# Differential attention on eight cores: PV matmuls two chunks behind the scores, three probability buffers, one PSUM tile per accumulator, a third accumulator in the output projection

**Profile.** The page is one execution under the profiler, slowest core; times in us unless marked ns, Lnnn a source line. Parts: engine busy times, 40 slices in busy tenths (PEclk is TensorE's granted clock), DMA queues, the critical chain, the costliest instruction groups (busy, mean ns, idle before and its releaser), DMA issues.

```text
span 3321.0 us, 44421 instructions; the slowest of 8 cores (3314.0 to 3321.0 us)
## 1 busy us (share of the span) xinstructions
PE 3005.9 (91%) x16387; PEld 1386.6 (42%) x16640; DVE 1279.4 (39%) x1521; ACT 1270.7 (38%) x1283; POOL 45.4 (1%) x85
## 2 busy tenths in 40 slices
PE   1999999999999999999999999999999998886997
PEld 1435353535353535353535353535353533432443
DVE  0122323233333333333333333333333336777576
ACT  0161616161717161717171717171717172323233
POOL 0000000000000000000000000000000000000000
PEclk9999999999999999999999999999999998997998
DMA  9666010101010101010101011111100042345333
GB/s 159 139 178 157 12 27 13 27 13 25 14 25 15 24 15 24 16 22 18 21 19 21 19 19 21 18 21 17 23 1 7 21 126 73 102 111 164 126 114 114
DMA packets 93424, 172.75 MB, mean 52 GB/s; under 512 B 68160, under 2 KB 68160, under 8 KB 86688
## 3 DMA queue, kind: packets, MB, share of 16 engines
q0 software_dynamic: 14016, 86.38, 13.2%
q1 hardware_dynamic: 79200, 83.51, 8.2%
HBM read 174.07 MB, written 50.33 MB: 68 GB/s over the span
## 4 chain that ended last, share of the span: by engine, by line
PE 83%; DVE 6%; ACT 4%; issue 3%; another core or an unknown queue 2%; DMA 1%; DVEq 0%; ACTq 0%; SPq 0%
PE pO L267 15%; PE psB L234 13%; PE psA L234 13%; PE pS L271 12%; PE psB L253 7%; PE psA L253 6%; ACT pb L289 4%; PE pffnA L684 3%; PE pffnB L684 3%; PE psA L222 3%; PE psB L222 3%; PE pattnL L478 2%; PE pattnH L478 2%; DVE st L43 1%
## 5 line engine op out<-in xcount | busy, mean ns | idle before, releaser
L289 ACT ACTIVATE pb<-psA 128x1024 bf16<-128x1024 f32 x512 | 524.6, 1025 | 1278.2 <-PE psA L253 1278.2
L271 PE MATMUL pS<-pb,ones 128*128 128x512 bf16 x2000 | 597.7, 378 | 2.5
L289 ACT ACTIVATE pb<-psB 128x1024 bf16<-128x1024 f32 x512 | 524.6, 1025 | 131.1 <-PE psB L253 131.1
L267 PE MATMUL pO<-pb,vv 128*128 128x512 bf16 x1008 | 379.7, 377 | 114.1 <-ACT pb L289 99.0
L234 PE MATMUL psB<-xTb,wq 128*128 128x512 bf16 x2000 | 460.4, 379 | 2.5
L234 PE MATMUL psA<-xTb,wq 128*128 128x512 bf16 x2000 | 457.8, 379 | 2.8 <-DVE vv L43 0.3
L43 DVE RECIPROCAL r<-sc_ 128x512 f32<-128x512 f32 x128 | 429.2, 3353 | 13.6 <-DVE r L43 0.5
L43 DVE COPY sc_<-pS 128x1024 f32<-128x1024 f32 x64 | 78.4, 1224 | 900.8 <-PE pS L271 900.8
L267 PE MATMUL pO<-pb,v 128*128 128x512 bf16 x1024 | 386.8, 378 | 3.8 <-issue 3.8
L253 PE MATMUL psB<-q,k 128*128 128x512 bf16 x1008 | 301.0, 379 | 11.7 <-DVE k L43 10.9
L267 PEld LDWEIGHTS pO<-pb,vv 128*128 128x128 bf16 x1024 | 98.0, 96 | 504.3 <-issue 495.8
(11 more groups left out here) (82 smaller groups left out, 1738.1 us busy)
## 6 DMA issues: line engine op xcount, KB each, us to landing
wq<-wqkv POOLq DMA_DIRECT2D x15, 2560.0 KB, 19.3
xin<-x SPq DMA_DIRECT2D x16, 1024.0 KB, 9.1
out<-oo SPq DMA_DIRECT2D x16, 1024.0 KB, 4.8
xTb<-xT POOLq DMA_DIRECT2D x4, 2048.0 KB, 40.0
stg<-wo POOLq DMA_DIRECT2D x16, 512.0 KB, 6.6
wob<-stg SPq DMA_DIRECT2D x16, 512.0 KB, 2.7
stg<-wffn POOLq DMA_DIRECT2D x16, 512.0 KB, 4.9
wfb<-stg SPq DMA_DIRECT2D x16, 512.0 KB, 2.9
```

Of the source, the lines that this page charges most:

```text
L267: te.matmul(pO[:, j * 512:(j + 1) * 512], vv[:, cc * 128:(cc + 1) * 128], pslc, start=(cc == 0), stop=(cc == NC_ - 1))
L271: mm = te.matmul(pS[:, j * 512:(j + 1) * 512], ones_sb[:], pslc, start=(cc == 0), stop=(cc == NC_ - 1))
L289: sc.activation(pb_sb[:, (c % 2) * 1024:(c % 2) * 1024 + 1024], sbank[c % 2][:], AF.Exp, scale=INV_SQRT_HD,).then_inc(sEXP, 1)
```

**Old kernel.**

| what | value |
|---|---|
| time before (2 runs) | 3323.91 us median, 3322.29 to 3325.53 |
| profiled execution's own time | 3322.53 us |
| its span, the slowest core | 3321.0 us (all cores 3314.0 to 3321.0) |
| busy: PE (TensorE), PEld, DVE, ACT | 3005.9, 1386.6, 1279.4, 1270.7 us |
| chain that ended last, by engine | PE 83%, DVE 6%, ACT 4% |
| mean granted TensorE clock | 0.984 |
| 25 us of attention, from 1690 us: PE busy, ACT busy, clock | 22.71 us, 18.01 us, 1.00 |
| 25 us of projections, from 1765 us: PE busy, ACT busy, clock | 24.89 us, 0.00 us, 1.00 |
| PE waits put down to ACT's pb (L289), whole span | 99.0 us in 121 waits |
| PE waits put down to the load of ocol, output projection | 39.9 us in 7 waits |
| PE waits put down to DVE's zz, output projection | 7.8 us in 1 wait |

**Reference program.**

```python
q1, k1, q2, k2, v = [heads(x @ w.T) for w in (q1_w, k1_w, q2_w, k2_w, v_w)]
attn1 = softmax(q1 @ k1.T / sqrt(128)); attn2 = softmax(q2 @ k2.T / sqrt(128))
attn  = merge_heads((attn1 - lam * attn2) @ v) @ o_w.T
x = layernorm(x + attn)
q, in_scale = per_token_quant_int8(x)
ffn = ((q @ weight.T) * in_scale * w_scale + bias).astype(float16)
out = layernorm(x + ffn)
```

**Modification.** The PV matmuls of a chunk are issued after the S matmuls of the chunk two further on, and across the groups of a head (the loop runs over all 64 chunks of the head). pb has three buffers in place of two. pO and pS become four tiles of one bank, pO0, pO1, pS0 and pS1; in a group's last chunk the order is pO0, pS0, pO1, pS1, each with a semaphore of its own, and the copies out are halves that wait for one of them each. In the output projection the two accumulators become three, taken in turn. The list of semaphores, which gains sPO0, sPO1 and sPS0, is left out of the diff.

```diff
--- before.py
+++ after.py
...
@@ -126,7 +126,7 @@
             k2_sb = Eb(nc.sbuf_tensor("k2", [128, S], BF16))
             v_sb = Eb(nc.sbuf_tensor("vv", [128, S], BF16))
             v2_sb = Eb(nc.sbuf_tensor("v2", [128, S], BF16))
-            pb_sb = Eb(nc.sbuf_tensor("pb", [128, 2048], BF16))
+            pb_sb = Eb(nc.sbuf_tensor("pb", [128, 3072], BF16))
             oc_sb = Eb(nc.sbuf_tensor("oc", [128, 3072], F32))
             sc_sb = Eb(nc.sbuf_tensor("sc_", [128, 3072], F32))
             r1_sb = Eb(nc.sbuf_tensor("r1", [128, 512], F32))
@@ -137,8 +137,10 @@
             stg_sb = Eb(nc.sbuf_tensor("stg", [128, 2 * D], BF16))
             psA = Eb(nc.psum_tensor("psA", [128, 1024], F32))
             psB = Eb(nc.psum_tensor("psB", [128, 1024], F32))
-            pO = Eb(nc.psum_tensor("pO", [128, 1024], F32))
-            pS = Eb(nc.psum_tensor("pS", [128, 1024], F32))
+            pO0 = Eb(nc.psum_tensor("pO0", [128, 512], F32))
+            pO1 = Eb(nc.psum_tensor("pO1", [128, 512], F32))
+            pS0 = Eb(nc.psum_tensor("pS0", [128, 512], F32))
+            pS1 = Eb(nc.psum_tensor("pS1", [128, 512], F32))
             blk = blkM
             sbank = [psA, psB]
             projb = [psA, psB]
@@ -240,43 +242,54 @@
                             mm.then_inc(sPM, 1)
                             g += 1
 
-                    for qt in range(QT):
-                        grp = h * QT + qt
-
-                        def s_issue(qt_, c):
-                            s = (h * QT + qt_) * NC_ + c
-                            if qt_ == 0 and c < 2:
-                                te.wait_ge(sPD, h * 33 + 32 + c)
-                            if s >= 2:
-                                te.wait_ge(sEXP, s - 1)
-                            for j, (kk, qq) in enumerate(((k1_sb, q1_sb), (k2_sb, q2_sb))):
-                                te.matmul(
-                                    sbank[c % 2][:, j * 512:(j + 1) * 512],
-                                    kk[:, c * 128:(c + 1) * 128],
-                                    qq[:, qt_ * 512:(qt_ + 1) * 512],
-                                    start=True, stop=True,
-                                ).then_inc(sS, 1)
-
-                        def pv_issue(cc):
-                            te.wait_ge(sEXP, grp * NC_ + cc + 1)
-                            if cc == 0 and grp > 0:
-                                te.wait_ge(sOC, grp)
-                                te.wait_ge(sOC2, grp)
-                            for j, vv in enumerate((v_sb, v2_sb)):
-                                pslc = pb_sb[:, (cc % 2) * 1024 + j * 512:(cc % 2) * 1024 + (j + 1) * 512]
-                                te.matmul(pO[:, j * 512:(j + 1) * 512], vv[:, cc * 128:(cc + 1) * 128],
-                                          pslc, start=(cc == 0), stop=(cc == NC_ - 1))
-                            for j in range(2):
-                                pslc = pb_sb[:, (cc % 2) * 1024 + j * 512:(cc % 2) * 1024 + (j + 1) * 512]
-                                mm = te.matmul(pS[:, j * 512:(j + 1) * 512], ones_sb[:], pslc,
-                                               start=(cc == 0), stop=(cc == NC_ - 1))
-                            mm.then_inc(sPVD, 1)
-
-                        for c in range(NC_):
-                            s_issue(qt, c)
-                            if c >= 1:
-                                pv_issue(c - 1)
-                        pv_issue(NC_ - 1)
+                    def s_issue(k):
+                        qt_, c = k // NC_, k % NC_
+                        s = (h * QT + qt_) * NC_ + c
+                        if k < 2:
+                            te.wait_ge(sPD, h * 33 + 32 + k)
+                        if s >= 2:
+                            te.wait_ge(sEXP, s - 1)
+                        for j, (kk, qq) in enumerate(((k1_sb, q1_sb), (k2_sb, q2_sb))):
+                            te.matmul(
+                                sbank[c % 2][:, j * 512:(j + 1) * 512],
+                                kk[:, c * 128:(c + 1) * 128],
+                                qq[:, qt_ * 512:(qt_ + 1) * 512],
+                                start=True, stop=True,
+                            ).then_inc(sS, 1)
+
+                    def pv_issue(k):
+                        qt_, cc = k // NC_, k % NC_
+                        grp = h * QT + qt_
+                        s = grp * NC_ + cc
+                        te.wait_ge(sEXP, s + 1)
+                        if cc == 0 and grp > 0:
+                            te.wait_ge(sOC, grp)
+                            te.wait_ge(sOC2, grp)
+                        b = (s % 3) * 1024
+                        p0 = pb_sb[:, b:b + 512]
+                        p1 = pb_sb[:, b + 512:b + 1024]
+                        if cc < NC_ - 1:
+                            te.matmul(pO0[:], v_sb[:, cc * 128:(cc + 1) * 128], p0, start=(cc == 0), stop=False)
+                            te.matmul(pO1[:], v2_sb[:, cc * 128:(cc + 1) * 128], p1, start=(cc == 0), stop=False)
+                            te.matmul(pS0[:], ones_sb[:], p0, start=(cc == 0), stop=False)
+                            te.matmul(pS1[:], ones_sb[:], p1, start=(cc == 0),
+                                      stop=False).then_inc(sPVD, 1)
+                        else:
+                            te.matmul(pO0[:], v_sb[:, cc * 128:(cc + 1) * 128], p0,
+                                      start=False, stop=True).then_inc(sPO0, 1)
+                            te.matmul(pS0[:], ones_sb[:], p0,
+                                      start=False, stop=True).then_inc(sPS0, 1)
+                            te.matmul(pO1[:], v2_sb[:, cc * 128:(cc + 1) * 128], p1,
+                                      start=False, stop=True).then_inc(sPO1, 1)
+                            te.matmul(pS1[:], ones_sb[:], p1,
+                                      start=False, stop=True).then_inc(sPVD, 1)
+
+                    for k in range(QT * NC_):
+                        s_issue(k)
+                        if k >= 2:
+                            pv_issue(k - 2)
+                    pv_issue(QT * NC_ - 2)
+                    pv_issue(QT * NC_ - 1)
 
             @blk.scalar
             def _(sc):
@@ -284,18 +297,20 @@
                     for c in range(NC_):
                         s = grp * NC_ + c
                         sc.wait_ge(sS, sS_after[(grp, c)])
-                        if s >= 2:
-                            sc.wait_ge(sPVD, s - 1)
+                        if s >= 3:
+                            sc.wait_ge(sPVD, s - 2)
                         sc.activation(
-                            pb_sb[:, (c % 2) * 1024:(c % 2) * 1024 + 1024],
+                            pb_sb[:, (s % 3) * 1024:(s % 3) * 1024 + 1024],
                             sbank[c % 2][:], AF.Exp,
                             scale=INV_SQRT_HD,
                         ).then_inc(sEXP, 1)
-                    sc.wait_ge(sPVD, NC_ * (grp + 1))
+                    sc.wait_ge(sPO0, grp + 1)
                     if grp >= 3:
                         sc.wait_ge(sCB, grp - 2)
-                    sc.copy(oc_sb[:, (grp % 3) * 1024:(grp % 3) * 1024 + 1024],
-                            pO[:]).then_inc(sOC2, 1)
+                    sc.copy(oc_sb[:, (grp % 3) * 1024:(grp % 3) * 1024 + 512], pO0[:])
+                    sc.wait_ge(sPO1, grp + 1)
+                    sc.copy(oc_sb[:, (grp % 3) * 1024 + 512:(grp % 3) * 1024 + 1024],
+                            pO1[:]).then_inc(sOC2, 1)
 
 
             vchain = [None, 0]
@@ -349,11 +364,13 @@
                         grp = h * QT + qt
                         if grp >= 2:
                             divide(grp - 2)
-                        ve.wait_ge(sPVD, NC_ * (grp + 1))
+                        ve.wait_ge(sPS0, grp + 1)
                         if grp >= 3:
                             ve.wait_ge(sCB, grp - 2)
                         b = (grp % 3) * 1024
-                        ve.tensor_copy(sc_sb[:, b:b + 1024], pS[:], inc=(sOC, 1, grp + 1))
+                        ve.tensor_copy(sc_sb[:, b:b + 512], pS0[:])
+                        ve.wait_ge(sPVD, NC_ * (grp + 1))
+                        ve.tensor_copy(sc_sb[:, b + 512:b + 1024], pS1[:], inc=(sOC, 1, grp + 1))
                 divide(H * QT - 2)
                 divide(H * QT - 1)
                 vchain[0] = ve.last
@@ -382,8 +399,9 @@
                 pattnH = Ec(nc.psum_tensor("pattnH", [128, 1024], F32))
                 ptrA = Ec(nc.psum_tensor("ptrA", [128, 1024], BF16))
                 ptrB = Ec(nc.psum_tensor("ptrB", [128, 1024], BF16))
+                pattnC = Ec(nc.psum_tensor("pattnC", [128, 1024], F32))
                 blk2 = blkM
-                path = [pattnL, pattnH]
+                path = [pattnL, pattnH, pattnC]
                 trb = [ptrA, ptrB]
                 wosem = [sWO, sWO2, sWO3, sWO4]
 
@@ -465,10 +483,13 @@
 
                     for tt in range(NT):
                         for half in range(2):
```

(15 more changed lines are left out.)

**After the run.** Run time went down by 3.8%.

| | before | after |
|---|---|---|
| time, median | 3323.72 us (10 runs) | 3195.31 us (11 runs) |
| ratio, 95% interval | | 0.9624, 0.9599 to 0.9649 |
| profiled execution's span, slowest core | 3321.0 us | 3194.2 us |
| granted TensorE clock, that core | 0.984 | 0.984 |
| first output-projection matmul, core 6 | 2744.2 us | 2625.5 us |

The kernel is faster by 128.4 us. On core 6, which is the core of the rows of before, attention ends 118.7 us earlier and the output projection is shorter by 11.7 us (330.6 against 318.9).

The account below looks back on a forecast made before the run. TensorE was taken to bound the attention stretch while waiting for ScalarE. Gains of 70 us at turns within heads and 28 us in groups ending a head sum to 98 us, giving 3225 us, range 3195 to 3256.

Parts of the forecast that it names:

- the turns within heads: Attention, between groups of one head: 1.45 us gained at each of 48 turns, pairs included, 70 us in all.
- the groups that end a head: Attention, last group of each head: 16 groups gain their pairs and the last wait, 1.8 us each, 28 us.
- the output projection: Output projection: a third accumulator saves one wait of some 8 us at most; other waits are for data; counted as nothing.
- The pairs: Attention, inside a group: PV waiting for the exponential costs 0.19 us per pair, 1.5 us per group; the lag removes it.
- the two half copies of pO: At the turn, ScalarE's copies: about 1.2 us for both halves, estimated from the whole one's 1.01, within a 2.9 us chain.
- the crossing: At the turn, next scores are already there; TensorE has 0.86 us of work and stalls 2.05 us, as long as before.
- The way to a slower kernel: Attention: denser matmuls lower the granted clock; 7% less eats the gain, 12% gives about 3400 us; chance of slower 0.02.

**Why the prediction was right, and where its sizes were off.**

The forecast was 3225 us, range 3195 to 3256, a gain of some 98 us from 3324; the kernel took 3195.31 us, a gain of 128.4. The direction, and the reason given for most of it, held. All three terms came out too small, none made up for another: 70 us for the turns within heads was 79, 28 for the groups that end a head was 37, and nothing for the output projection was 10, together 126 of the 128. That the range held the time is luck: it stands 0.3 us inside the lower end, and five of the eleven runs lie below that end.

**The main cause is the lag.** Issuing the PV matmuls two chunks behind the scores, with a third probability buffer, and nothing else of the change, brought the kernel before from 3323.7 to 3196.4 us: 127.3 us, all of the gain. Taking the lag alone out of the kernel after, with the third buffer kept, made it 3283.6 us, so that buffer by itself is not the cause; whether the lag needs it was not run. In the trace a pair of chunks that took 2.77 us takes 2.59, since TensorE no longer stands behind the exponential of the chunk whose scores it has just made, and the last PV of a group no longer waits 0.44 us; a group within a head takes 22.25 us with the lag alone where it took 24.18.

**The pairs.** A wait of 0.19 us in each pair of chunks was named, 1.5 us in each group, and said to go. Right: every chunk inside a group in the trace after lasts 1.29 or 1.30 us.

**The turn within a head**, from one group's last PV to the next group's work. The prediction said that TensorE would stall there for 2.05 us, as long as before, and so counted 1.45 us of gain for each of 48 turns, 70 us. The stall is 1.80 us (before it was 1.74 and another 0.44 ahead of the last PV) and the gain 1.65, 79 us. The mis-sized term is the two half copies of pO, put at about 1.2 us together by an estimate from the whole copy's 1.01. Each does take 0.59 us, but the second starts 0.48 after the first and the exponential 0.48 after the second: 0.96 us, which makes the chain from the last PV to the waiting scores 2.67 us and not 2.9. The Trainium skill ("ScalarE: Activation LUTs", section "What ACT_TABLE_LOAD costs") states that back-to-back activations overlap by some 93 ns; the trace agrees, with 0.59 - 0.48 = 0.11 us.

**The groups that end a head.** Put at 1.8 us each, 28 us. From the first S of a head to the next head's projection took 96.71 us before (1647.88 to 1744.59) and takes 89.42 after (1580.81 to 1670.23), 7.29 less. Three turns give 3 x 1.65 = 4.95, so 2.34 are left for the fourth group, 37 us over 16 heads. Of the surplus of 0.5 us 0.2 is the head's first PV, which before stood behind the head's first exponential: from the second chunk's S to the next matmul passed 0.84 us (1649.16 to 1650.00) and now pass 0.64 (1582.09 to 1582.73). Another 0.14 is the wait before the last PV, put at 0.3 and in truth 0.44 (1742.86 to 1743.73 for two matmuls that need 0.43), and 0.1 one PV in the first chunks that started 0.71 us after its S (1653.64 to 1654.35) and not 0.43 or 0.62.

**The output projection.** The prediction counted nothing for the third accumulator, and said that it could save one wait of some 8 us at most. Alone it gave 8.1 us (3323.5 to 3315.4). The step that failed is putting at nothing a wait that it had itself priced: VectorE reaches its first addition at 2764.49 us with or without the third accumulator, but with a third accumulator half a tile more is done by then, and the stage ends 10.3 us earlier. The wait also had a second price: the 32 matmuls behind it took 9.79 us where a half takes 7.07, at a granted clock of 0.54 at their start.

**The parts do not all help.** The prediction took the crossing, the two chunks of scores issued across a group's border ahead of its last PV, as harmless, and priced the turn without asking what it would be without them. It costs: with each group's last PV issued before the next group's scores, all else of the change kept, the kernel takes 3159.9 us, 35.4 less. The turn is set by a chain, the last PV, the copies, the exponential, the third S of the next group. It lasts 2.67 us from the last PV with the crossing and 2.77 without. With the crossing, TensorE has already done the two S that would have filled it, and only 0.86 us of PV is left; without it 1.72 us of work is there. The crossing moves work from inside the wait to ahead of the instruction that starts the wait.

**How the parts add up.** The lag alone gives 127.3 us. The third accumulator and the split tiles with their early copies, added to it, give 36.5 (3196.4 - 3159.9). By the third accumulator's 8.1 us alone 28 of them would be the copies'; by the traces of core 6 24.1 lie in the attention stage, which ends at 2589.7 and not 2613.8 us, and the rest in the output projection. The crossing takes 35.4 back. So the whole change stands level with its main part alone, which a comparison of before and after could not have told.

**The way to a slower kernel.** It was said to be that denser matmuls would lower the granted clock. They did not: the clock of the slowest core is 0.984 in both kernels. It is the waits that lower it. With the copies put back behind the group's last matmul, TensorE's recorded wait at a turn grew from 1.65 to 2.29 us, and at 21 of the 48 turns on core 6 the clock then stood at 0.50 for 3.4 us. The kernel took 3270.8 us, 75 more than after: 31 for the later copies themselves, 37 for the clock, and some 7 for TensorE's waits for VectorE's eviction of v at the start of the next head, 8.3 us in 15 places. The Trainium skill ("TensorE: Matmul & The Clock Gate", section "What's actually happening") states that the array's clock is released by activity and falls back to half when it idles; the rows agree in kind: full clock before the wait, 0.50 behind it, full again after some matmuls.

Open: why only some of the turns with the longer wait lost the clock.

**What to carry to other kernels.**

Where an engine alternates between making an input for another engine and using its result, put the use one step further behind than the other engine's latency seems to need, and give it one more buffer: here the waits of 0.19 us in each pair, which the profile shows as no wait at all, and those at group ends were worth 127 us, 4% of the time. At a turn where a chain through another engine cannot be avoided, issue first what starts the chain (the last accumulating matmul, then its copy) and keep independent work to fill it; work prefetched ahead of that start is lost as filling. Try the parts of a change one by one: this one held a part worth 127 us and another that cost 35, and without the latter the kernel was the fastest of all, at 3159.9 us.

**What the runs showed of the hardware that was not expected.**

- A wait of TensorE of 2.29 us in the records was followed at 21 of 48 turns on core 6 by 3.4 us at half the granted clock, and those of 1.65 to 1.9 us at the 48 turns of the kernel after never, on none of the eight cores. The length of one wait is not all that counts: in the first chunks of the program waits of 0.58 and 1.38 us, with only two matmuls between them, were followed by the same drop on core 6 of the kernel before, and on three cores of the kernel after. In the records the lower level shows as matmuls of 512 columns that start 0.43 us apart (1534.45, 1534.88, 1535.31) and not 0.215.
- Consecutive ScalarE instructions overlap by about 0.1 us: copies of 0.59 us started 0.48 us apart.
- In the kernel before a PV matmul at a turn, which waits for an exponential and for both copies, starts 0.35 or 0.36 us after the exponential's end in 42 of 48 places (1698.30 to 1698.65), though at that place both copies had ended by 1697.67; the program's very first PV, which waits for the exponential alone, starts 0.14 us after it (149.86 to 150.00), and so does an S matmul (1605.11 to 1605.25). Why is not shown.
